# Causal masks by a stack row and two 64x64 triangles, pads from SBUF, four tile slots

## What was changed

The pad rows go from SBUF to the regions of the experts, without the copy in device memory in between for the first two groups; row tiles and first weights have four slots each; the expert of a tile is shifted out of its row number, which saves a register load. The mask of the diagonal blocks of the scores, before one 128x128 matmul for each half of the pair, is now two matmuls with 64x64 triangles, and the 64x64 block above the diagonal is masked by four more contraction rows of the stack (52 instead of 48 rows for the scores, 58 and 61 for the later ones). These rows are built once in the setup, by GpSimd and VectorE. The next batch's norm and projections come four or five steps later. For batch 0 VectorE takes the remainder of the projection straight from PSUM. ScalarE preloads its tables by hand.

```diff
 LAMBDA_MIN = 1e-30
-REGION = BATCH * SEQ + P
-SPARE = E * REGION
+REGION = 2 * BATCH * SEQ
+SPARE = (E - 1) * REGION + BATCH * SEQ + P
...
 SPARE_AT = [SPARE + E * P, SPARE, SPARE]
+assert SPARE + PADS * P <= E * REGION and REGION & (REGION - 1) == 0
...
 ROW = D + 1
-W1_SLOTS = 3
+W1_SLOTS, TIN_SLOTS = 4, 4
...
 PARTS = 3
+HALF_ROWS = BPB
+AUX = ROWS + HALF_ROWS
+AUX_ROWS = HALF_ROWS + 3 * PARTS
...
 RESIDUAL = 6
-NEXT_NORM, NEXT_PROJ, NEXT_V = 12, (18, 23, 26), 29
+NEXT_NORM, NEXT_PROJ, NEXT_V = 17, (22, 27, 30), 33
...
             load_second(sp)
+            sp.wait_ge(pool_set, SET_PAD)
+            sp.dma_start(PAD.rearrange("(k p) d -> p k d", p=P), padding).then_inc(pad_out, 16)
         def spare_rows(eng):
-            eng.wait_ge(pad_out, 16)
-            eng.dma_start(XS[1][SPARE:SPARE + (PADS - E) * P, :], PAD[E * P:PADS * P, :]).then_inc(spare_zero, 16)
+            eng.dma_start(XS[1][SPARE:SPARE + (PADS - E) * P, :].rearrange("(k p) d -> p k d", p=P),
+                          padding[:, E:PADS, :]).then_inc(spare_zero, 16)
...
                 step(pool.memset(maskb[:], 0.0))
-                step(pool.memset(auxb[:], 1.0))
+                step(pool.memset(auxc[:], 1.0))
+                step(pool.memset(halfb[0:32, 0, :], 1.0))
+                step(pool.memset(halfb[0:32, 1, :], MASKED))
...
                 step(ones)
-                step(pool.affine_select(out=auxb[:], in_=auxb[:], compare_op=ALU.is_ge, fill=0.0, base=PARTS - 1,
-                                        pattern=[[0, SEQ]], channel_multiplier=-1))
+                for k in range(2):
+                    step(pool.affine_select(out=halfb[0:32, k, :], in_=halfb[0:32, k, :], compare_op=ALU.is_ge, fill=0.0,
+                                            base=-64 * k, pattern=[[1, SEQ]], channel_multiplier=-P))
+                step(pool.affine_select(out=auxc[:, 0:1], in_=auxc[:, 0:1], compare_op=ALU.is_ge, fill=0.0,
+                                        base=HALF_ROWS + PARTS - 1, pattern=[[0, 1]], channel_multiplier=-1))
+                step(pool.affine_select(out=auxc[:, 1:2], in_=auxc[:, 1:2], compare_op=ALU.is_ge, fill=0.0,
+                                        base=-HALF_ROWS - PARTS, pattern=[[0, 1]], channel_multiplier=1))
                 pool.wait_ge(pool_set, n[0])
-                step(pool.affine_select(out=auxb[:], in_=auxb[:], compare_op=ALU.is_ge, fill=1.0, base=4 * PARTS - 1,
-                                        pattern=[[0, SEQ]], channel_multiplier=-1))
+                for k in range(2):
+                    step(pool.affine_select(out=halfb[0:32, k, :], in_=halfb[0:32, k, :], compare_op=ALU.is_ge, fill=0.0,
+                                            base=P // 2 - 1 + 64 * k, pattern=[[-1, SEQ]], channel_multiplier=P))
+                step(pool.affine_select(out=auxc[:, 0:1], in_=auxc[:, 0:1], compare_op=ALU.is_ge, fill=0.0,
+                                        base=-HALF_ROWS, pattern=[[0, 1]], channel_multiplier=1))
...
             v.tensor_scalar(lam1[:], lamt[:, 1, :], 1.0, None, ALU.add).then_inc(dve_set, 1)
+            v.wait_ge(pool_set, NSET_POOL)
+            for t in range(3):
+                half = halfb[0:AUX_ROWS, min(t, 1), :].rearrange("r (a n) -> r a n", a=1).to_broadcast([AUX_ROWS, 2, SEQ])
+                if t == 0:
+                    v.tensor_copy(auxb[0:AUX_ROWS, t], half)
+                else:
+                    ins = v.tensor_scalar(auxb[0:AUX_ROWS, t], half, auxc[0:AUX_ROWS, t - 1:t], None, ALU.add)
+            ins.then_inc(dve_set, 1)
...
             eng.wait_ge(table, TABLE * k + TABLE_COUNTS)
-            eng.wait_ge(pad_out, 16)
+            if k == 2:
+                eng.wait_ge(pad_out, 16)
+            else:
+                eng.wait_ge(pool_set, SET_PAD)
...
                 n = eng.value_load(cnti[0:1, k, e:e + 1], min_val=0, max_val=BATCH * SEQ)
-                eng.dma_start(XS[COPY_OF[k]][bass.ds(n + e * REGION, P), :], PAD[e * P:(e + 1) * P, :]).then_inc(padded[k], 16)
+                eng.dma_start(XS[COPY_OF[k]][bass.ds(n + e * REGION, P), :],
+                              PAD[e * P:(e + 1) * P, :] if k == 2 else padding[:, e, :]).then_inc(padded[k], 16)
...
         def load_tile(sp, t, routing):
-            s, s3, k = t % 2, t % W1_SLOTS, group_of(t)
+            s, s3, k = t % TIN_SLOTS, t % W1_SLOTS, group_of(t)
...
                 sp.wait_ge(padded[k], 16 * E)
-                if k >= 1:
-                    sp.wait_ge(spare_zero, 16)
+                sp.wait_ge(pad_out, 16)
+                sp.wait_ge(spare_zero, 16)
...
             row = sp.value_load(tiler[0:1, t:t + 1], min_val=0, max_val=SPARE_AT[k] + (E - 2) * P)
-            e = expert(sp, t)
-            if t >= 2:
-                sp.wait_ge(tinT_p, t - 1)
-                sp.wait_ge(home_d, t - 1)
+            e = (row >> (REGION.bit_length() - 1)).with_bounds(min_val=0, max_val=E - 1)
+            if t >= TIN_SLOTS:
+                sp.wait_ge(tinT_p, t - TIN_SLOTS + 1)
+                sp.wait_ge(home_d, t - TIN_SLOTS + 1)
...
                     pe.wait_ge(single_a, SINGLE[name])
+                if name in (("proj", 0, 1), ("proj", 0, 2), ("v", 0)):
+                    pe.wait_ge(res_p, SINGLE[name] - SINGLE["proj", 0, 0])
...
             def filled_pair(a, *name):
-            def mask_pe(pe, o, mask, n):
-                return pe.matmul(o, identb[:], mask[:].rearrange("p (a c) -> p a c", a=1).to_broadcast([P, n, P]),
-                                 start=True, stop=False, skip_group_check=True)
+            def mask_pe(pe, o, n):
+                for half in range(2):
+                    r = slice(64 * half, 64 * half + 64)
+                    pe.matmul(o[r, :, r], identb[r, r],
+                              maskb[r, r].rearrange("p (a c) -> p a c", a=1).to_broadcast([64, n, 64]),
+                              start=True, stop=False, skip_group_check=True)
...
                 o = empty_pair(pe, "s", g)
+                if g == 0:
+                    pe.wait_ge(aux_in, 16 * 2)
                 for par in range(2):
-                    mask_pe(pe, o[:, par, 0:len(items) * W].rearrange("p (m c) -> p m c", c=W)[:, :, i * P:], maskb, len(items))
+                    mask_pe(pe, o[:, par, 0:len(items) * W].rearrange("p (m c) -> p m c", c=W)[:, :, i * P:(i + 1) * P], len(items))
...
                     for par in range(2):
-                        r = slice(64 * par, 64 * par + ROWS)
+                        r = slice(64 * par, 64 * par + AUX)
...
+            def rest_first(v, t):
+                taken(v, "proj", 0, t)
+                v.scalar_tensor_tensor(out=full_of(0, t)[:], in0=single[:], scalar=scales[t], in1=parts_of(0, t)[:, 0, :],
+                                       op0=ALU.mult, op1=ALU.subtract).then_inc(res_p, 1)
...
                         store_sp(sp, b, t)
-            def aux_rows(eng, k):
-                par, t, h = k // 4, 1 + k // 2 % 2, k % 2
-                row, src = 64 * par + ROWS, 3 * PARTS * (t - 1)
-                eng.wait_ge(pool_set, NSET_POOL)
-                eng.dma_start(stack[row:row + 3 * PARTS, :, t, h, :],
-                              auxb[src:src + 3 * PARTS, :].rearrange("r (a n) -> r a n", a=1)
-                              .to_broadcast([3 * PARTS, STACKS, SEQ])).then_inc(aux_in, 16)
+            def aux_rows(eng, par):
+                row = 64 * par + ROWS
+                eng.wait_ge(dve_set, 5)
+                eng.dma_start(stack[row:row + AUX_ROWS].rearrange("r s t h n -> r s (t h n)"),
+                              auxb[0:AUX_ROWS].rearrange("r (a t) h n -> r a (t h n)", a=1)
+                              .to_broadcast([AUX_ROWS, STACKS, 6 * SEQ])).then_inc(aux_in, 16)
             def ahead_sp(sp, t):
-                if t in (26, 27, 28, 29):
-                    store_part(sp, 0, *((0, 1), (1, 2), (2, 2), (2, 1))[t - 26])
+                if 25 <= t < 30:
+                    store_part(sp, 0, *((0, 2), (0, 1), (1, 2), (1, 1), (2, 2))[t - 25])
...
         def first_act(a):
-            a.wait_ge(pool_set, SET_PAD)
-            a.wait_ge(x_in[BATCH - 1], 16)
-            a.dma_start(PAD.rearrange("(k p) d -> p k d", p=P), padding).then_inc(pad_out, 16)
+            a.preload_act_table_set("natural_log_exp_and_others")
...
                 route1.norm.act(a, b, bank[b % 2])
-                if b == 1:
+                if b == 2:
...
             setup_act(a)
+            a.preload_act_table_set("gelu_and_others")
...
                 gelu_act(a, t)
-                if 1 <= t <= 4:
-                    pad(a, 1, [2 * t - 1])
+                if 1 <= t <= 3:
+                    pad(a, 1, [t - 1])
...
                 route1.scatter_pool(pool, b, b)
-                if b == 1:
+                if b == 2:
...
             pad(sp, 0, range(0, E, 2))
+            spare_rows(sp)
...
                 load_tile(sp, t, route1)
-                if t == 3:
-                    spare_rows(sp)
```

(53 more changed lines are left out.)

## The program it belongs to

```python
# x: (4, 512, 128); 8 experts, F = 512; 16 heads of 8
x = x + 0.5 * moe(layernorm(x))      # moe: argmax(x @ wr + br) picks one expert per row,
                                     # gelu(x @ w1[e] + b1[e]) @ w2[e] + b2[e]
x = x + attn(layernorm(x))
x = x + 0.5 * moe(layernorm(x))

def attn(x):
    q, k1, k2, v = heads(x @ Wq.T), heads(x @ Wk1.T), heads(x @ Wk2.T), heads(x @ Wv.T)
    s1 = where(causal, q @ k1.T * SCALE, MIN); s2 = where(causal, q @ k2.T * SCALE, MIN)
    a = softmax(s1) - sigmoid(lambda_logit) * softmax(s2)
    a = a / max(sum(abs(a), -1), 1e-6)
    return (a @ v) @ Wo.T
```

## Where the time went without the edit

| | before |
|---|---|
| median of 3 runs | 713.21 us (712.92 to 714.44) |
| profiled execution, its own time | 709.3 us |
| its span | 707.5 us |
| mean granted TensorE clock | 0.862 |
| TensorE matmul busy | 541.2 us (76%), 4434 matmuls |
| VectorE busy | 413.5 us (58%) |
| ScalarE busy | 367.4 us (52%) |
| GpSimd busy | 356.2 us (50%) |
| mask matmuls (L897) | 352, 63.4 us busy, 266 ns each |
| row maxima (L1210) | 176, 196.2 us busy, 1123 ns each |

### Its profile

The page is one execution under the profiler, slowest core; times in us unless marked ns, Lnnn a source line. Parts: engine busy times, 40 slices in busy tenths (PEclk is TensorE's granted clock), DMA queues, the critical chain, the costliest instruction groups (busy, mean ns, idle before and its releaser), DMA issues.

```text
span 707.5 us, 13935 instructions
## 1 busy us (share of the span) xinstructions
PE 541.2 (76%) x4434; PEld 261.6 (37%) x4434; DVE 413.5 (58%) x855; ACT 367.4 (52%) x661; POOL 356.2 (50%) x587
## 2 busy tenths in 40 slices
PE   3377897688987978889797698898787875318992
PEld 3366786123322323223232222332222321218872
DVE  6442342865678775877867559778586545232222
ACT  1133574046767567577475647756558763104550
POOL 6653343124455456665548646555566657322441
PEclk9999999559999889999799769999799885557996
DMA  8565758303101113011012310110100005025664
GB/s 238 132 172 163 192 156 242 128 4 126 53 33 37 36 48 110 23 35 40 4 36 77 110 37 6 36 30 11 52 6 4 2 2 150 17 50 159 170 170 133
DMA packets 51607, 57.15 MB, mean 81 GB/s; under 512 B 8648, under 2 KB 35792, under 8 KB 51520
## 3 DMA queue, kind: packets, MB, share of 16 engines
q1 hardware_dynamic: 43812, 46.49, 22.9%
q0 software_dynamic: 2720, 5.59, 2.3%
q10 hardware_dynamic: 5004, 4.19, 2.3%
HBM read 38.22 MB, written 19.70 MB: 82 GB/s over the span
## 4 chain that ended last, share of the span: by engine, by line
PE 44%; DVE 20%; POOL 9%; ACT 8%; issue 7%; DMA 6%; SPq 4%; ACTq 1%; DVEq 0%; POOLq 0%
DVE NM L1210 9%; PE sums L960 7%; PE sums L973 5%; DVE arena L1237 5%; PE pair L667 5%; PE pair L913 5%; PE pair L655 5%; PE pair L897 4%; PE pair L929 4%; ACT arena L1077 3%; POOL arena L1345 2%; DMA arena<-in_L_ffn_w_dram 2%; PE pair L943 2%; PE single L986 2%; POOL arena L1360 1%
## 5 line engine op out<-in xcount | busy, mean ns | idle before, releaser
L1210 DVE TENSOR_REDUCE NM<-pair 128x2 f32<-128x1024 f32 (+3 forms) x176 | 196.2, 1123 | 111.6 <-PE pair L913 111.3
L1077 ACT ACTIVATE arena<-pair 128x1024 f32<-128x1024 f32 (+1 forms) x160 | 150.5, 943 | 53.2 <-PE pair L929 51.5
L1345 POOL TENSOR_SCALAR_AFFINE_SELECT arena<-arena 128x512 f32<-128x512 f32 x128 | 91.1, 718 | 122.8 <-ACT arena L1077 96.7
L1237 DVE TENSOR_TENSOR arena<-arena 128x1024 f32<-128x1024 f32 (+1 forms) x96 | 105.8, 1106 | 19.6 <-POOL arena L1360 19.6
L960 PE MATMUL sums<-arena,VE 128*32 128x128 f32 (+3 forms) x1024 | 101.7, 484 | 13.3 <-POOL arena L1345 9.9
L1086 ACT ACTIVATE arena<-pair 128x1024 f32<-128x1024 f32 (+1 forms) x96 | 85.1, 893 | 31.1 <-PE pair L943 27.2
L701 POOL DMA_INDIRECT rows_by_token<-arena,home x53 | 51.2, 967 | 94.6 <-DVE arena L696 92.9
L679 ACT ACTIVATE arena<-pair,B1T 128x128 f32<-128x128 f32 x212 | 60.6, 367 | 64.2 <-PE pair L655 54.3
L897 PE MATMUL pair<-maskb,identb 128*128 128x128 bf16 (+2 forms) x352 | 63.4, 266 | 33.4 <-DVE NM L1210 29.4
L1360 POOL TENSOR_SCALAR_AFFINE_SELECT arena<-arena 128x256 f32<-128x256 f32 (+1 forms) x96 | 61.5, 642 | 52.5 <-ACT arena L1086 52.3
L929 PE MATMUL pair<-stack 54*128 54x128 bf16 (+3 forms) x512 | 69.8, 323 | 9.5 <-DVE NM L1210 4.8
(11 more groups left out here) (190 smaller groups left out, 583.0 us busy)
## 6 DMA issues: line engine op xcount, KB each, us to landing
arena<-in_L_ffn_w_dram SPq DMA_DIRECT2D x53, 256.0 KB, 2.9
stack<-stacks SPq DMA_DIRECT2D x94, 96.0 KB
stacks<-parts SPq DMA_DIRECT2D x9, 384.0 KB, 2.6
arena<-rows_by_expert SPq DMA_DIRECT2D x53, 64.5 KB
stacks<-parts SPq DMA_DIRECT2D x10, 256.0 KB, 2.9
arena<-rows_by_token SPq DMA_DIRECT2D x7, 256.0 KB, 3.4
stacks<-parts SPq DMA_DIRECT2D x10, 128.0 KB, 2.7
X<-in_L_attn_x_dram SPq DMA_DIRECT2D x4, 256.0 KB, 4.2
```

What stands on the lines that cost most here:

```text
L1077: a_.activation(of_pars(st, h, len(items)), o[:, :, 0:len(items) * W], ACT.Exp).then_inc(pair_a, 1)
L1210: v.tensor_reduce(NM[:, n % 2].rearrange("p (b g i) -> p b g i", b=2, i=BPB)[:, :, at:at + m, w - 1], pair[:, AT_PAIR["s", g] % 3, :, 0:m ...
L1237: v.tensor_tensor(e1, e1, e2c, ALU.max).then_inc(u_d, 1)
L1345: return pool.affine_select(out=e, in_=e, compare_op=ALU.is_ge, fill=0.0, base=0, pattern=[[0, 4], [1, P]], channel_multiplier=-1)
```

## Timing with the edit

Run time went down by 2.7%.

The changed kernel takes 692.4 us (median of four executions, 687.0 to 698.8) where the kernel before took 713.1 us beside it. The ratio is 0.973, 95% interval 0.967 to 0.978: some 20 us less. Some executions of a kernel fall into a slower state at a lower granted clock, and all ratios and intervals leave these out. The profiled execution took 693.55 us, its span is 691.4 us, its mean granted TensorE clock 0.866 (before 0.862).

What follows compares the result with a forecast made beforehand. The prediction took attention to be paced by VectorE's row maxima and TensorE taking turns on the chain. Gains of 7 (mask), 2 (norm), 3 (first expert stage) and 1, less 2 for setup, made 713.2 - 11 = 702 us, range 691 to 713.

Steps and rivals of the forecast that it cites:

- the later norm: Attention: next batch's norm moves five steps later; of 4.2 us TensorE waits for it, 2 us were counted as gain.
- the second expert stage: Second expert stage: together with the single product of batch 0, forecast to give 1 us.
- the first expert stage: First expert stage: TensorE waits 4.8 us for gathered rows; slots, SBUF pads and one register load less should take 3.
- the mask: Attention scores: mask matmuls have 28 us of the chain; halves overlapping would save 11, counted as 7 us.
- the 38% of the sum: Mask to first score matmul: 0.22 and 0.54 us estimated to become 0.14 and 0.33, some 38% less.
- The 28 us of the chain: Mask matmuls' share of the chain that ended last, taken as 0.04 x 707.5 = 28 us.
- the remainder of batch 0's projections: Batch 0's single product: counted with the second expert stage as a gain of 1 us together.
- The late setup of GpSimd: Setup: VectorE waits for all of GpSimd's later, larger setup, then builds the mask rows; forecast to cost 2 us.
- The way to the other side: 64x64 mask matmuls run one after another, +8; late setup costs 6; slots and norm give 5: 722 us; slower 0.14.

Runs made afterwards that it cites:

- a fourth: The changed kernel with two row slots and three weight slots instead of four each, register load still saved: 711.2 us in one execution.

## Looking back

### Why the prediction was right, and which steps of it failed

The forecast was 702 us with a range of 691 to 713, and faster at 0.80; measured were 692.4 us, just inside the range. Direction and range held, in part by luck. The gain of 20 us is nearly twice the 11 that were forecast, and only one term of the sum came out near its size: against the forecast, the later norm brought some 8 us more and the second expert stage some 6 more, and the first expert stage nearly 11 less, so that the misses partly cancelled.

- **The main cause of the outcome** is attention, 15.9 us less between the first and the last row maximum. Two parts of the change make it up: the mask, 6.4 us (with the mask put back alone the stretch is 404.0 us instead of 397.6, and the kernel's ratio to before 0.982 instead of 0.973), and the later norm and projections of the next batch, 10.3 us (with both put back the stretch is 414.3 us and the ratio 0.999). The stretch of 397.6 us is not one lucky execution: in three other runs with the same attention code and a like clock it is 393.4 to 396.9. In a fourth, at a granted clock of 0.85, it is 409.0.
- **The mask, forecast 7 us: 6.4 measured, with one estimate too low.** It was reasoned that the two halves overlap in the array, and that time taken off the mask counts only where the chain runs through TensorE. Two small matmuls do run at once (0.21 ns a column against 0.42). The pair of masks over one block takes 0.18 us where 0.14 was estimated; over four blocks 0.34, where 0.33 was. The part of 0.11 us that does not depend on the columns did not halve, and 128 of the 176 pairs are over one block. Over all pairs the time from mask to scores fell by about a fifth (0.22 to 0.18, 0.32 to 0.23 and 0.54 to 0.34 us by width), not by the 38% of the sum. The 28 us of the chain came from a share rounded to 4%; unrounded it is 3.6%, 25 us. That the 7 fits is partly luck.
- **The later norm, forecast 2 us: mis-sized, 10 to 12 measured.** The step looked at the one wait of 4.2 us that names the norm, and counted half. With norm and projections put back on top of the mask the stretch took 414.3 us, with the mask alone 404.0, and most of the 10.3 us is in no wait that names the norm: the same matmuls ran 7.8 us shorter at a granted clock of 0.89 instead of 0.86. That the clock is the way it works is not shown.
- **The second expert stage, forecast within 1 us: mis-sized, 7.2 measured.** TensorE's waits there were short and scattered, so little seemed to be had. The pace was in SyncE's queue, 2.2 us a tile where TensorE needs 1.9. With the register load put back the 23 tiles take 50.2 us, with fewer slots 49.1, against 44.7 with both and 51.9 before.
- **The first expert stage, forecast 3 - 2 = 1 us gained: wrong in sign, 9.7 us lost.** The first tiles did get faster, 22.9 us from tile 0 to tile 8 instead of 27.1. Neither the saved register load nor the slots is seen to be the cause: tile 0 to tile 7 takes 19.9 us (23.3 before), 20.7 with the register load put back and 20.1 with fewer slots. Three costs outweighed it. The first tile waits for the store of spare rows, which takes 15.07 us in packets of 516 bytes, together with the pads (+5.6); with pads and spare rows from device memory again the first tile came 4.8 us earlier. Two stores of 390 KB hold up the row load of tile 9 for 9.18 us (+8.1 on the gap); split into ten, it takes 3.81. And the remainder of batch 0's projections, now taken by VectorE from the one PSUM bank, makes TensorE wait three times 1.2 us; this had been counted as a small gain. That the first two would be on the path could not be read from the old rows of waits; both are orders of issue and sizes in the diff.
- **The late setup of GpSimd, forecast to cost 2: hidden.** It costs 7.06 us on VectorE once the first tile comes early, as it does with the old pads; in the changed kernel the late first tile covers it.
- **The way to the other side** asked that the 64x64 matmuls run one after the other. They do not. Its other half, a late setup that costs 6, did not come true either; the first stage did lose 9.7 us, but by the three costs above.

The first stage's loss does not follow from one thing: with the old pads the kernel takes 0.975 of before, with ten small stores 0.980, both no better than 0.973. Each removes one wait and meets the next. With the mask and the next batch's norm put back the time is that of the kernel before (0.999), so what the rest of the change brings and what it costs come to about nothing together. What would be had with the old pads, the small stores and a shorter setup in one kernel was not tried.

### What to carry to other kernels

When a loop of tiles shows no long wait on its busiest engine, compare the distance of two issues on the queue that feeds it with the time that engine needs for a tile: 2.2 against 1.9 us was worth 7 us here, and took both a shorter loop and more slots. Ask of every copy in device memory that a change saves how the data leaves instead: the pads and spare rows went out of SBUF in rows of 516 bytes, kept all DMA engines busy, and the store that the first tile waits for took 15 us. And a step that moves work off a crowded place can bring more than the waits that name it, so price it by the stretch and its granted clock as well as by its own rows.

### What the runs showed of the hardware

- Two 64x64 matmuls on disjoint rows and columns of the array overlap: 0.21 ns a column instead of 0.42, with a fixed 0.13 us for the group of four against 0.11 us for two 128x128 ones.
- A 64 KB row load took 9.18 us while two stores of 390 KB from 13 partitions were issued within 5 us around it, and 3.81 us when these went out as ten stores of 78 KB.
- The eight pad stores of 64.5 KB for the first group took 8.5 to 11.6 us each from SBUF (issued from 16.9 to 22.4 us, packets of 516 bytes) and 2.2 to 3.0 us each from device memory (issued from 24.1 to 28.2 us, packets of 4128 bytes, with the pads put back). From 24 to 28 us the DMA share was 1.23 at 130 GB/s with the first form, and 0.66 at 144 GB/s with the second in the kernel before. Packet size and the number of stores at a time change together here; no run takes them apart.
